# Layer 1's expert answers with 128 contraction rows in place of 64, half of the copy on ScalarE

### Which function is being tuned?

```python
def swiglu(x, w1, w2, w3):
    return jax.nn.silu(x @ w1) * (x @ w3) @ w2
...
scores = jax.nn.softmax(xf @ Wg, axis=-1)
weights, indices = jax.lax.top_k(scores, TOP_K)
...
for e in range(E):
    ...
    xg = xf[tok]
    out = swiglu(xg, W1[e], W2[e], W3[e]) * w[:, None]
    y = y.at[tok].add(out)
```

### Which lines change?

The down weights of layer 1 are loaded to both halves of the partitions. Tile values in `hT` now keep the partitions on which the transpose left them: the first half of the columns has values on partitions 0 to 63, the second half on 64 to 127, and the other partitions hold zeros that VectorE writes once per pass. VectorE copies the upper half, ScalarE the lower one, with a semaphore of its own, and the answers' matmul takes all 128 rows.

```diff
-        dn1 = dn1_place[0:F1, :, :]
+        dn1 = dn1_place
...
+        lower_before = lambda n: n - end_group[mix_order[1]]
...
-                [(dn1, a["L1_ffn_W2"].rearrange("e f d -> f e d"))],
+                [(dn1[u * F1:(u + 1) * F1, :, :], a["L1_ffn_W2"].rearrange("e f d -> f e d")) for u in range(P // F1)],
...
+                    if layer and first + 2 <= n < end + 2:
+                        k = n - 2
+                        act.wait_ge(m_t, k + 1)
+                        if k >= 2:
+                            act.wait_ge(m_d, k - 1)
+                        nc.scalar.copy(hT[F1:P, k % 2, GRP * F1:2 * GRP * F1], bank[3][F1:P, 0:GRP * F1]).then_inc(m_hT2, 1)
...
+                if layer:
+                    nc.vector.memset(hT[F1:P, :, 0:GRP * F1], 0.0)
+                    nc.vector.memset(hT[0:F1, :, GRP * F1:2 * GRP * F1], 0.0)
...
-                        cols = GRP * f
-                        for half in range(P // f):
-                            ins = nc.vector.tensor_copy(hT[0:f, k % 2, half * cols:(half + 1) * cols],
-                                                        bank[3][half * f:(half + 1) * f, 0:cols])
-                        ins.then_inc(m_hT, 1)
+                        nc.vector.tensor_copy(hT[0:f, k % 2, 0:GRP * f], bank[3][0:f, 0:GRP * f]).then_inc(m_hT, 1)
...
                     if n:
                         pe.wait_ge(m_hT, n)
+                    if layer and n > first:
+                        pe.wait_ge(m_hT2, lower_before(n))
...
                     pe.wait_ge(m_hT, n + 1)
+                    if layer:
+                        pe.wait_ge(m_hT2, lower_before(n + 1))
...
-                        ins = mm(columns(bank[4 + n % 2], t), columns(hT[0:f, n % 2, :], at),
+                        ins = mm(columns(bank[4 + n % 2], t), columns(hT[:, n % 2, :], at),
                                  weights[:, bass.ds(expert[n][t], D)], start=True, stop=True)
```

More of the change, by code:

```diff
@@ L315, in two_layer_block @@
         m_hT = signal("m_hT")
+        m_hT2 = signal("m_hT2")
         m_d = signal("m_d")
@@ L367, in two_layer_block @@
         heads_before = [sum(kind == "L" for kind, k in ORDER[:n]) for n in range(len(ORDER))]
+        assert [l for l, _ in mix_order] == [0, 0, 1, 1]
+        lower_before = lambda n: n - end_group[mix_order[1]]
         part_of = lambda b: b // PER
@@ L417, in _ @@
                  (gu1[:, :, F1:], a["L1_ffn_W3"].rearrange("e d f -> d e f"))],
-                [(dn1, a["L1_ffn_W2"].rearrange("e f d -> f e d"))],
+                [(dn1[u * F1:(u + 1) * F1, :, :], a["L1_ffn_W2"].rearrange("e f d -> f e d")) for u in range(P // F1)],
             ]
-            assert [len(v) for v in loads] == [9, 3, 14, 2, 1]
+            assert [len(v) for v in loads] == [9, 3, 14, 2, 2]
             def weights(n):
@@ L1852, in _ @@
                     for n in ({0: (1,), 1: (2, 3, 4)}[k[0]] if k[1] == 0 else ()):
-                        pe.wait_ge(s_w[n], 16 * (3, 14, 2, 1)[n - 1])
+                        pe.wait_ge(s_w[n], 16 * (3, 14, 2, 2)[n - 1])
                     mixture(k)
```

### What did one profiled run look like?

The page is one execution under the profiler, slowest core; times in us unless marked ns, Lnnn a source line. Parts: engine busy times, 40 slices in busy tenths (PEclk is TensorE's granted clock), DMA queues, the critical chain, the costliest instruction groups (busy, mean ns, idle before and its releaser), DMA issues.

```text
span 1903.7 us, 33283 instructions
## 1 busy us (share of the span) xinstructions
PE 1684.0 (88%) x11440; PEld 1457.4 (77%) x11440; DVE 1148.0 (60%) x2832; ACT 933.1 (49%) x1605; POOL 1046.1 (55%) x917
## 2 busy tenths in 40 slices
PE   6999996998998898997977898998959999989887
PEld 4777775776787688887866786888948778879776
DVE  4555752554676696555647756856637665666545
ACT  3555542364664555345533325456523345556644
POOL 0000761187367057667770008777788888888860
PEclk9999997998998899999988888999979999999989
DMA  4433444646232102673346665122239974343430
GB/s 143 153 117 119 170 143 135 201 93 180 78 126 78 61 28 84 173 181 71 128 107 182 173 159 123 48 64 85 67 78 225 237 157 78 67 89 67 78 52 12
DMA packets 243777, 219.42 MB, mean 115 GB/s; under 512 B 20768, under 2 KB 213664, under 8 KB 243616
## 3 DMA queue, kind: packets, MB, share of 16 engines
q0 software_dynamic: 64128, 63.75, 16.5%
q1 hardware_dynamic: 93568, 86.43, 15.5%
q10 hardware_dynamic: 85920, 67.12, 11.1%
HBM read 101.34 MB, written 115.88 MB: 114 GB/s over the span
## 4 chain that ended last, share of the span: by engine, by line
PE 42%; POOL 28%; DVE 10%; issue 9%; DMA 7%; ACT 3%; ACTq 0%; SPq 0%; POOLq 0%; DVEq 0%
POOL yk L597 19%; POOL rows_in L556 9%; PE psum L1621 5%; PE psum L1528 4%; PE psum L1517 4%; PE psum L1746 3%; PE psum L1641 3%; DMA sc<-d_xn 2%; PE psum L1736 2%; PE psum L1683 2%; PE psum L1579 2%; PE psum L1610 2%; PE psum L1725 2%; DMA xe<-rows_in 2%; PE psum L1727 2%
## 5 line engine op out<-in xcount | busy, mean ns | idle before, releaser
L597 POOL DMA_INDIRECT yk<-rows_out,slots x384 | 584.4, 1522 | 211.2 <-issue 115.8
L556 POOL DMA_INDIRECT rows_in<-sc,slots x384 | 401.1, 1045 | 119.1 <-issue 87.5
L890 ACT ACTIVATE qT<-psum 128x512 f32<-128x512 f32 x256 | 139.6, 594 | 164.1 <-PE psum L1736 159.3
L1384 DVE TENSOR_TENSOR v<-psum,causal 128x512 f32<-128x512 f32 x128 | 87.9, 690 | 203.6 <-PE psum L1746 203.6
L1736 PE MATMUL psum<-ident,xT 128*128 128x128 f32 x1024 | 141.9, 282 | 65.5 <-ACT qT L890 65.5
L852 ACT COPY xT<-psum 128x512 f32<-128x512 f32 x256 | 144.3, 590 | 103.6 <-PE psum L1727 97.7
L1725 PE MATMUL psum<-w_hi,x_hi 128*128 128x512 f32 x384 | 173.0, 451 | 14.9 <-DVE x_lo L1360 9.5
L1736 PEld LDWEIGHTS psum<-ident,xT 128*128 128x128 f32 x1024 | 116.5, 143 | 90.8 <-issue 78.9
L763 ACT COPY xeT<-psum 128x512 f32<-128x512 f32 x116 | 67.8, 584 | 218.5 <-PE psum L1610 218.4
L551 POOL COPY sc<-wk 128x4 f32<-128x4 f32 x96 | 26.9, 281 | 252.5 <-DVE slots L1093 137.1
L1621 PE MATMUL psum<-gu,xeT 128*128 x928 | 164.3, 324 | 0.0
(11 more groups left out here) (179 smaller groups left out, 3434.5 us busy)
## 6 DMA issues: line engine op xcount, KB each, us to landing
xe<-rows_in SPq DMA_DIRECT2D x116, 264.0 KB, 3.5
rows_out<-ye ACTq DMA_DIRECT2D x116, 256.0 KB, 3.7
rows_in<-gu SPq DMA_DIRECT2D x44, 480.0 KB
sc<-d_xn POOLq DMA_DIRECT2D x32, 256.0 KB, 3.9
rows_in<-sc,slots POOLq DMA_INDIRECT x384
yk<-rows_out,slots POOLq DMA_INDIRECT x384, 3.6
rows_in<-gu SPq DMA_DIRECT2D x11, 432.0 KB, 6.4
xa<-L_attn_X SPq DMA_DIRECT2D x8, 512.0 KB, 5.1
```

The costliest lines, as they stand in the source:

```text
L556: nc.gpsimd.indirect_dma_start(rows_in[layer][part_h], bass.IndirectOffsetOnAxis(ap=slots[layer][b][:, j:j + 1], axis=0), sc[i][:, t, :], ...
L597: nc.gpsimd.indirect_dma_start(back_place(layer, b)[:, t, :], None, rows_out[layer][part_of(b)], bass.IndirectOffsetOnAxis(ap=slots[layer] ...
L890: nc.scalar.activation(dst[:, h * BANK:(h + 1) * BANK], bank[2 + j % 2], ACT.Silu).then_inc(t_tT, 1)
```

### How long did it take before?

| what | value |
| --- | --- |
| time, median of 3 | 1894.13 us |
| profiled execution, its time | 1905.51 us |
| its span | 1903.7 us |
| TensorE busy | 1684.0 us (88%) |
| VectorE busy | 1148.0 us (60%) |
| ScalarE busy | 933.1 us (49%) |
| GpSimd busy | 1046.1 us (55%) |
| granted TensorE clock, mean | 0.938 |
| chain that ended last, by engine | PE 42%, POOL 28%, DVE 10%, issue 9%, DMA 7%, ACT 3% |

### Did it help?

The edit saved 0.52% of the run time.

The kernel with the change took 1886.26 us (median of 11 runs, 1881.05 to 1894.29); the kernel before, in the same rounds, 1897.87 us (median of 11, 1892.88 to 1902.36). The ratio is 0.9948 with a 95% interval of 0.9932 to 0.9964: 0.52% faster, about 9.9 us. (The ratios here are not quotients of the two medians; those are 11.6 us apart.)

A forecast was written before the change was run, and what follows sets the result against it. The prediction took layer 1's first pass, followed by GpSimd's scatter and gathers, as the bound; 4 us from VectorE's copy and 4 us from the clock gave 1894 - 8 = 1886 us, between 1873 and 1899.

The forecast's parts named there:

- The path: Layer 1's first pass, 985 to 1131 us, delays GpSimd's scatter and gathers; the second pass lies off that chain.
- VectorE's copy, 4 us: First pass: one 417 ns copy per group leaves VectorE, about 24 delayed groups, up to 10 us, counted as 4.
- the lost 34 us: First pass beyond forty steady groups: lost mainly before 1080 us, TensorE waiting for late row loads, once 5.44 us.
- The undisturbed group: Steady part of the first pass: a group takes 2.79 us, set by TensorE; forty would be 112 us.
- The clock, 4 us: First pass: full rows may keep TensorE's clock up after short gaps; up to 10 us, under half a chance, counted 4.
- The small terms: ScalarE has room for its copy, and the second 1 MB load lies long before its use; no time counted.

### Why was the prediction right, and where it was not?

The kernel got faster by 0.52% (1886.26 us against 1897.87), because layer 1's first pass of experts got shorter (137.2 to 124.2 us in the profiles; 135.5 us in another execution with the old first pass) and all that follows hangs on its end. With the whole change in that pass alone the kernel took 1881.82 us against 1894.52 (ratio 0.9927); with the whole change in the second pass alone it took 1899.58 us against 1898.55 (ratio 1.0017). The forecast of 1886 us had this place right.

**The path.** The prediction took the first pass as what the tail hangs on, since GpSimd's scatter follows it and GpSimd is then busy to the last gather, and counted nothing for the second. Both held: with the change in the second pass alone that pass went from 120.4 to 111.7 us and nothing came of it, because 224 gathers of GpSimd take their 437 us beside it. In seven kernels they took 435 to 438 us from the first start to the last, and 58 to 59 us were left after it.

**VectorE's copy, 4 us.** The prediction had the copy leave VectorE, rows load earlier and TensorE's gaps get shorter. One part of this held: TensorE waited 4.7 us in the first pass for VectorE's second copy, and 0.3 us once ScalarE did it with the answers still over 64 rows. That it waits less for rows is not shown: waits put down to their loads fell from 12.4 to 7.1 us there, but waits ahead of the same transposes with no releaser shown rose from 3.4 to 8.6. Most of that kernel's shorter pass was TensorE's busy time, 126.9 to 119.4 us for the same matmuls, with the granted clock at 0.95 in place of 0.90. So what the copy gave came in good part through the clock, for which the prediction had a separate term. The prediction put the lost 34 us down to waits for rows in the main, one of them of 5.44 us. That is the length of a load; TensorE waited 2.81 us for it, 4.38 us at most for any, and 18.8 us were without work in all. The other 15 us were busy time beyond forty undisturbed groups. The size is known poorly: ScalarE's copy alone was worth 0.54% (0.32 to 0.76) in both passes and 0.17% (-0.05 to 0.40) in the first pass alone. The 4 us lie inside the second range and below the first.

**The undisturbed group.** This is the step that failed. The prediction took 2.79 us per group as fixed by TensorE, 112 us for forty, put its change at nothing, and looked for the gain only in the other 34 us. The runs showed that this floor moves: 2.44 us with 128 rows. The matmul itself takes no less (275 ns against 272), but the way from 128 rows to 64 and back, once per group, cost 0.35 us: in the trace before, the loads of stationary operands stand idle for 0.17 us on the way in, and load and matmul start together at both borders; after the change each load there starts about 0.1 us before its matmul, beside the matmuls before it. The order of the same matmuls shows it: with two answers of each group over 64 rows and two over 128, a group took 2.83 us when the two kinds were kept together and 3.22 us when they alternated, and the kernels took 1892.01 and 1906.29 us. The Trainium skill, "TensorEngine Tiling (Array Packing)", section Key Properties, says that a change of the tiling mode, not of the tile alone, drains TensorE; the trace is in line with it if a matmul over 64 rows is such a mode, with 0.35 to 0.39 us for a way there and back in this stream of fp32 matmuls.

**The clock, 4 us.** The prediction gave less than half a chance that full rows keep the clock up after a short gap. Whether they do stays open. Over the first pass the granted clock was 0.93 to 0.95 in the four kernels with all its answers over 128 rows, and 0.90 and 0.89 in the two with the first pass of before; but with 64 rows and ScalarE's copy it was 0.95 and 0.91, and with half of the answers over 64 rows 0.94 or 0.90 by their order alone. The gaps before the matmuls differed too, and their length alone does not tell the clock: at one place, with the same code, it stayed at the high level after 2.46 us without work in one kernel (eight matmuls in 1.06 us) and fell to the low one soon after 2.60 us in another (1.21 us, the next eight 1.91 us). Rows and gaps were not varied apart, so none of the measured gain is put down to full rows holding the clock. In the later part of the pass, where hardly a wait interrupts the groups and the clock was 1.00 before and after, the gain of 0.35 us per group isn't the clock's. What the clock gave back in the first pass with the whole change is, as an estimate, 3 us: TensorE's busy time fell by 16.8 us (126.9 to 110.1), of which forty times 0.35 us are 14.

**Where the rest of that gain went.** Forty groups times 0.35 us are 14 us, yet 128 rows alone gave 0.27% (5 us; 0.26% with them in the first pass alone). In the first part of the pass a group ends when its rows arrive and VectorE's copies are done, not when TensorE is: with 128 rows and both copies on VectorE, TensorE's waits for rows were 15.4 us and for the copies 6.4 us (12.4 and 4.7 before). That is a reason for the two parts to belong together; how much each adds to the other is not settled.

**The small terms.** ScalarE had room: it did a copy in 368 ns, and the whole gained. The second load of the down weights lands before 860 us and is first used at 992.

The total came out within a microsecond of the median with one term missing, the switch of rows. That closeness is luck: the 4 us booked for full rows and the clock filled the place of a term that was left out, and single runs of one kernel spread over 13 us. How the gain divides stays open. 128 rows alone gave 0.26 and 0.27%; ScalarE's copy alone gave 0.17% in the first pass and 0.54% in both; the whole change gave 0.73% in the first pass and 0.52% in both.

### What carries over to other kernels?

Look at the loads of stationary operands where matmuls over part of the rows sit in a stream of matmuls over all of them: if load and matmul start together at both borders, zeros in the unused rows may be cheaper than the switch (here 0.35 us per group), and if it must stay, group the matmuls of one kind. A group period that equals TensorE's work is no floor until the gaps inside it are accounted for. And when a stage has two passes, ask for each what starts at its end: here 8.7 us off one pass were worth nothing, and 11 to 13 us off the other were all of what was measured.

### What did the runs show that was not expected?

- Going from matmuls over 128 rows to matmuls over 64 and back cost 0.35 us (2.79 against 2.44 us per group) and 0.39 us (3.22 against 2.83), with matmul times of 272 and 275 ns.
- Gap length alone did not tell whether TensorE came back at the low level of its clock. In the kernel with 64 rows and ScalarE's copy in both passes, eight matmuls took 1.06 us after a gap of 2.46 us and 1.92 us after one of 1.89 us. At the place of the first, a kernel with the same code in this pass had a gap of 2.60 us, and the clock fell within the group behind it.
- Two executions of the same first pass, with 64 rows and ScalarE's copy, took 126.4 and 131.6 us, at granted clocks of 0.95 and 0.91.
